# Two transformer layers on one core: value matmuls one group behind the scores, with two buffers of exponentials

## What was changed

The ring of exponentials has two buffers instead of three, and the value matmuls (and the copy of their finished product out of its bank, which goes by the same constant) come one group after the scores instead of two. The third buffer, `prx`, is gone. No arithmetic changes.

```diff
 B_RING = 3
 PV_BANK = 3
-P_RING = 3
-PV_LAG = 2
+P_RING = 2
+PV_LAG = 1
...
         pr = Layout(2 * STAGE).take(2 * QUAD * CHUNK).rearrange("p (a h t) -> p a h t", a=2, h=QUAD)
-        prx = sb("prx", [P, QUAD, CHUNK])
-        prs = [pr[:, 0], pr[:, 1], prx[:, :, :]]
+        prs = [pr[:, 0], pr[:, 1]]
```

## The program it belongs to

```python
xn = _layernorm(x, axis=-1)
x = x + attn0(xn) + lora_experts(xn)      # base matmul + 8 experts of rank 16, sparsemax router
xn = _layernorm(x, axis=-1)
x = x + attn1(xn) + dequantised_ffn(xn)   # 4-bit or 8-bit table weights, chosen by the token's norm

# attn, per head: softmax(q @ k.T / sqrt(16)) @ v, then the output projection;
# attn1 masks what lies above the diagonal with -inf before the softmax
```

## Where the time went without the edit

| | before |
|---|---|
| time, median of 3 runs | 2226.25 us (2226.14 to 2241.98) |
| the profiled execution: time, span | 2251.74 us, 2249.8 us |
| TensorE busy | 2062.4 us, 92% of the span |
| VectorE busy | 1321.8 us, 59% |
| ScalarE busy | 992.7 us, 44% |
| GpSimd busy | 372.5 us, 17% |
| granted TensorE clock, mean | 0.935 |

### Profiler output for the unedited kernel

One profiled execution on the slowest core, in us unless ns is written; L12 is line 12 of the kernel. 1 busy time (PEld: TensorE's weight loads), 2 busy tenths in 40 slices (PEclk: granted clock), 3 DMA queues, 4 the chain that ended last, 5 costly groups with the idle time before them and its releaser, 6 DMA issues. The chain is left out here.

```text
span 2249.8 us, 27514 instructions
## 1 busy us (share of the span) xinstructions
PE 2062.4 (92%) x10000; PEld 832.9 (37%) x10000; DVE 1321.8 (59%) x1712; ACT 992.7 (44%) x2065; POOL 372.5 (17%) x606
## 2 busy tenths in 40 slices
PE   5999967899999999999999799899999999989867
PEld 3545522223333333333332344343344434434323
DVE  3455425657999999989961123123357767767502
ACT  1011100005788788778875111102047667756630
POOL 2101000001011111121110301100013333333320
PEclk9999987888999999999998899999969999989988
DMA  6336267544243243264300334421425544474125
GB/s 229 126 126 166 97 157 126 122 98 97 45 84 47 46 77 54 46 115 70 48 8 5 112 111 154 112 98 70 103 51 87 82 68 81 79 142 67 29 83 169
DMA packets 151142, 207.42 MB, mean 92 GB/s; under 512 B 22512, under 2 KB 94192, under 8 KB 148976
## 3 DMA queue, kind: packets, MB, share of 16 engines
q1 hardware_dynamic: 122088, 153.95, 31.8%
q0 software_dynamic: 20960, 36.22, 6.7%
q10 hardware_dynamic: 7976, 15.69, 2.4%
HBM read 131.32 MB, written 73.40 MB: 91 GB/s over the span
## 5 line engine op out<-in xcount | busy, mean ns | idle before, releaser
L1048 DVE TENSOR_REDUCE mx<-pair 128x2 f32<-128x1024 f32 (+3 forms) x840 | 901.5, 1106 | 200.0 <-PE pair L1335 110.9
L750 ACT ACTIVATE arena<-bank 128x512 f32<-128x512 f32 (+3 forms) x1196 | 592.9, 563 | 235.9 <-PE bank L1365 232.2
L750 ACT ACTIVATE prx<-bank 128x512 f32<-128x512 f32 (+2 forms) x596 | 291.7, 546 | 129.8 <-PE bank L1365 129.2
L1381 PE MATMUL bank<-arena 128*32 128x512 f32 (+3 forms) x2072 | 274.9, 604 | 3.1 <-POOL arena L578 3.1
L1365 PE MATMUL bank<-qst_first,kst_first 50*128 50x512 f32 (+3 forms) x672 | 256.1, 466 | 7.8 <-ACT arena L750 4.8
L1122 PE MATMUL pair<-arena,wqkv 128*128 128x512 f32 x512 | 236.1, 611 | 17.7 <-DVE arena L990 14.7
L585 POOL DMA_DIRECT2D ctx<-cx x256 | 125.0, 495 | 592.0 <-ACT cx L650 590.3
L1365 PE MATMUL bank<-qst_third,kst_third 50*128 50x512 f32 (+3 forms) x560 | 210.9, 453 | 7.0 <-DMA qst_third<-mrow 4.2
L1365 PE MATMUL bank<-qst_second,kst_second 50*128 50x512 f32 (+3 forms) x560 | 208.2, 444 | 0.1
L1325 PE MATMUL pair<-kst_second,qst_second 48*128 48x512 f32 (+3 forms) x560 | 195.2, 454 | 13.6 <-DMA wqkv<-v_ones 8.7
L1325 PE MATMUL pair<-kst_first,qst_first 48*128 48x512 f32 (+3 forms) x560 | 185.3, 432 | 9.9 <-DMA arena<-v_ones 6.7
(11 more groups left out here) (141 smaller groups left out, 1924.1 us busy)
## 6 DMA issues: line engine op xcount, KB each, us to landing
q_parts<-arena SPq DMA_DIRECT2D x32, 512.0 KB, 2.8
k_parts<-arena SPq DMA_DIRECT2D x32, 512.0 KB, 2.8
v_ones<-arena SPq DMA_DIRECT2D x32, 512.0 KB, 3.2
arena<-v_ones SPq DMA_DIRECT2D x27, 512.0 KB, 10.1
qst_first<-q_parts SPq DMA_DIRECT2D x72, 128.0 KB, 4.5
kst_first<-k_parts SPq DMA_DIRECT2D x72, 128.0 KB, 7.6
wqkv<-code_halves SPq DMA_DIRECT2D x9, 1024.0 KB
res<-arena SPq DMA_DIRECT2D x32, 256.0 KB, 2.0
```

The costliest lines, as they stand in the source:

```text
L750: act.activation(o, banks[score_place(l, 4 * n + k) % B_RING][:, off:], ACT.Exp, scale=SCALE)\
L1048: dve.reduce_max(mx[:, it % 2, half, 2 * side:2 * side + 2, qt:qt + 1], pair[n % 2][:, :, 0:w], AX)\
L1381: ins = pe.matmul(banks[PV_BANK][VW * j:VW * (j + 1), off:], vst[l][it % NSTAGE][:, kt, VW * j:VW * (j + 1)], prs[n % P_RING][:, j, off:], ...
```

## Measured

The kernel now needs 3.6% more time.

| | before | after |
|---|---|---|
| median of the runs timed together | 2234.11 us (4 runs) | 2316.39 us (2310.20 to 2327.56, 4 runs) |
| ratio | | 1.0364, 95% interval 1.0313 to 1.0415 |
| the profiled execution: time, span | 2251.74, 2249.8 us | 2311.09, 2309.2 us |
| mean granted clock of that execution | 0.935 | 0.926 |

The change costs 82 us by the medians and 59 us between the two profiled spans: the profiled execution before (2251.74) was longer than its median, the one after (2311.09) a little shorter. Over 31 further runs made of it for this study the kernel before has a median of 2236.65 us, so the median known ahead (2226.25) was low.

The account below looks back on a forecast made before the run. The prediction took TensorE's in-order queue, with a closed loop round it in layer 0, as the bound. Its terms, 18 + 53 - 8 + 4 - 18 = 49 us, gave about 2275 us; it predicted 2272, 80% range 2248 to 2294.

Parts of the forecast that it names:

- The fourth exponential in the first attention: Layer 0: value matmuls wait for the fourth exponential of the group just before, 0.07 us per group, 256 groups, 18 us.
- Masks and exponentials in the second: Layer 1: late GpSimd masks cost 53 us over 16 steps, 8 absorbed by VectorE waits; unmasked groups add 4.
- The 8 us that were to vanish in waits for VectorE: Layer 1: some 8 of the 53 us of mask delays fall into waits for VectorE.
- Loads given back: Layer 1: stage buffer's reload starts one group earlier, so TensorE's 18.5 us of load waits nearly vanish; 18 us off.
- Two buffers hold nobody up: Ring of exponentials: values of group n-2 finish before exponentials of group n begin, so ScalarE isn't held up; no cost.

## Afterwards

### Why the prediction was too low

The main cause is TensorE's wait for GpSimd's mask in the second, causal attention: the waits make a step of it 3.1 us longer, and the clock that TensorE is granted is lower with them. With the lag of one group in that layer alone the kernel took 2299.87 us, 62 us (2.8%) more than the 2238.08 before; with it in the first attention alone, 2250.14, 12 us more. With the masks left out of the changed kernel it took 2220.82 us, 96 us less than the changed kernel's 2316.39; with the masks done on a tile that nobody reads, so that GpSimd works and TensorE doesn't wait, 2234.30. The forecast was 2272 us, with a range up to 2294. The direction, the place and the stalls were right; it was 44 us short, because what the stalls do to TensorE's clock was missing from it.

- **The fourth exponential in the first attention, 18 us forecast.** The mechanism was right, the size a little large: an undisturbed step went from 42.5 to 43.4 us, 15 us over 16 steps; with the lag shortened in that layer alone the ratio was 1.0061 [1.0019, 1.0103].
- **Masks and exponentials in the second, 53 less 8 plus 4, so 49 us forecast.** Right in sum: an undisturbed step went from 29.2 to 32.3 us, 3.1 us, or 50 over 16 steps. Reading, mask by mask, how far its end lay behind the start of the next value products gave this to a tenth of a microsecond a step. The 8 us that were to vanish in waits for VectorE weren't measured by themselves; TensorE's weight loads for the scores waited 102.9 us for VectorE after, 116.1 before.
- **Loads given back, 18 us forecast.** Right: TensorE's matmuls waited 18.5 us for loads before, and not at all after. With the masks left out and the reload held back by one group, 9.1 us of these waits came back and 15 steps took 478.7 us instead of 462.3; the whole kernel's time, 2225.60 us against 2220.82, is too close to tell.
- **Two buffers hold nobody up.** Nothing contradicts it: with three buffers kept, the two layers' ratios multiply to 1.0061 x 1.0277 = 1.034, against 1.0364 [1.0313, 1.0415] with two.
- **The step that failed is the one that is missing: the sum took TensorE's clock as it was.** It added the stalls as if every matmul kept its length. Over 15 steps of the second attention the granted clock went from 0.94 to 0.88, and the same 3,300 matmuls kept TensorE busy 484 us instead of 448. Of these 36 us about 14 are there at full clock too (28.65 and 29.59 us in an undisturbed step), so about 22 are the clock's. The lengths say the same. The 15 steps took 529.0 us, 44.5 more than 15 undisturbed ones of 32.3; before, they took 480.4, 42.4 more than 15 of 29.2, and 18.5 of that were loads, so 23.9 were left. That is 21 us on top of the stalls in these two executions. With the lag of one in that attention alone the same excess was 54 us; without masks it was 20 (462.3 against 15 x 29.5). A step with one fall of the clock took 34.1 us instead of 32.3.
- **The size of that missing term, over whole runs.** The mean clock was 0.940 before (31 runs) and 0.921 after (4); it was 0.919 with the short lag in the second attention alone (4), 0.941 with it in the first alone (10), 0.950 without masks (4) and 0.949 with masks that nobody waits for (10). The measured 82 us less the 47 of the other terms (15 + 50 - 18) leave 35. This is a remainder, not a measurement of the clock by itself. Two estimates fit it. As a matmul at 1.2 GHz takes twice its time at 2.4 (1.94 against 1.06 us for a value product), 0.019 of clock over 2316 us is at most 44 us. And among the 77 runs whose clock is on record, a run of the same kernel with 0.01 less clock took about 18 us longer, which gives 35 for 0.019.
- **The start was off too.** The forecast stood on a median of three runs, 2226.25; the four runs timed with the changed kernel have a median of 2234.11, and 31 further ones 2236.65. That is 8 to 10 us of the 44 between forecast and result.

The clock follows the waits and not the masks' work: masks that nobody waits for leave it at 0.949, masks that are waited for take it to 0.92. The Trainium skill, page "TensorE: Matmul & The Clock Gate", section "A second HAM failure mode: psum-queue depth-cycling", says that frequent short idle spells between groups of matmuls can make the clock go up and down between its two levels. The traces here agree with that: in an undisturbed step TensorE's matmuls wait six times for a mask, 0.25 to 0.53 us each, and in another step the clock is down at 0.50 for at least 5.6 us, less than 2 us behind the second of two such waits (0.49 and 0.44 us). What exactly sets off one fall, and why not every step has one, wasn't settled.

### What to carry to other kernels

A lag between a producer and TensorE has to cover the whole chain between them, not only the engine that fills the buffer: here the exponentials alone needed about one group (0.06 us short), exponentials and mask together a good half microsecond more. To price a shorter lag, take each use, subtract its start from the end of what it will newly wait for, and add these up where TensorE's queue runs in order; then add what the same stalls take from the clock, which came here to about 35 us, a remainder, on top of 47. A shorter lag also frees what the last reader holds one group sooner; where loads are waited for, that is worth a line of its own in the sum.

### What the runs showed of the hardware

- Waits of TensorE's matmuls for masks, 84 in the second attention (0.25 to 0.53 us each in an undisturbed step), go with a mean granted clock of 0.92 where 0.94 to 0.95 is had without them; over the 15 steps 0.84 to 0.88 against 0.93 to 0.96. One fall, with a mean clock of 0.90 over its step, made the step 1.8 us longer (34.13 against 32.34).
- A GpSimd selection over 128x512 float32 (four blocks of 128 columns in place) took 0.63 to 0.64 us as a rule (one of the 128 took 2.58), and the matmuls that waited for it started 0.05 to 0.06 us after its end (1721.10 to 1721.15, 1723.71 to 1723.77); from ScalarE's exponentials it was 0.05 as well.
- Leaving the 128 masks out of the kernel before made it 1.1% faster, although TensorE's matmuls waited 3.7 us for them in its trace. The clock (0.944 against 0.940) goes with some 8 of the 19 us; the rest wasn't followed up.
